# Turning attention probabilities by DMA instead of on TensorE, with scores three head pairs ahead

## What was changed

The probabilities stay with queries on partitions. The exponent is scaled by its bias; ScalarE rounds it to an fp16 hi half in three pieces (512, 512 and 484 columns), and GpSimd subtracts to get the lo half. SyncE then issues six DMA transposes per pair (three pieces, two halves), each 128x512 fp16 from SBUF to SBUF. They may start when U of the pair two before is done, as the turned tiles now have two buffers. TensorE computes scores three pairs ahead, and one step waits for all six transposes of its pair before its first U matmul. The two PSUM banks that held turned probabilities become banks for the text values and for turning the context. To make room in SBUF the projected queries go through DRAM and are loaded per batch. The order of the text and image work is shifted by some slots.

```diff
+        sp.wait_ge(job_hi, K)
+        sp.wait_ge(job_lo, K)
+        for s in range(2):
+            sp.dma_start(scr["q"][s], qT[s][:, :, :].rearrange("p m t -> p (m t)")).then_inc(q_stored, 16)
...
+    def load(self, sp, b):
+        for s in range(2):
+            for e in range(2):
+                h = slice(e * HD, (e + 1) * HD)
+                src = self.q[s].rearrange("p (m t) -> p m t", m=PAIRS)[h, :, b * NQ:(b + 1) * NQ]
+                sp.dma_start(self.tiles[b % 2][s][h, :, h], src).then_inc(self.loaded, 16)
...
     prob = m.sb("prob", [P, AUD])
-    PT = [m.sb(f"probT_{s}", [P, NCH, P], F16) for s in "hl"]
-    BD = [[m.sb(f"q_diag_{s}{i}", [P, PAIRS, P], F16) for s in "hl"] for i in range(2)]
+    prob_s = [[m.sb(f"prob_{s}{i}", [P, NCH * P], F16) for s in "hl"] for i in range(2)]
+    PT = [[m.sb(f"probT_{s}{i}", [P, NCH, P], F16) for s in "hl"] for i in range(2)]
+    BD = queries.tiles
...
     S = m.ps("S", [P, SB, 512])
-    PTb = m.ps("PT_bank", [P, 2, 512])
     Ub = m.ps("U_bank", [P, 512])
     M0 = m.ps("M0", [P, 512])
     M1 = m.ps("M1", [P, 512])
+    M2 = m.ps("M2", [P, 512])
+    M3 = m.ps("M3", [P, 512])
...
+    PIECES = (slice(0, 512), slice(512, 1024), slice(1024, AUD))
+    PT_LOADED = 32 * len(PIECES)
...
+        def turn_prob(r):
+
+            if r == 0:
+                sp.wait_ge(pad_zeroed, 4)
+            if r >= 2:
+                sp.wait_ge(u_ready, r - 1)
+            for n in range(len(PIECES)):
+                blocks, columns = slice(4 * n, 4 * n + 4), slice(512 * n, 512 * n + 512)
+                sp.wait_ge(psplit_hi, 3 * r + n + 1)
+                sp.dma_start_transpose(PT[r % 2][0][:, blocks, :], prob_s[r % 2][0][:, columns]).then_inc(pt_loaded[r % 2], 16)
+                sp.wait_ge(psplit_lo, 3 * r + n + 1)
+                sp.dma_start_transpose(PT[r % 2][1][:, blocks, :], prob_s[r % 2][1][:, columns]).then_inc(pt_loaded[r % 2], 16)
...
+            for p in range(PAIRS):
+                r = b * 8 + p
+                if r + 2 < LAST:
+                    turn_prob(r + 2)
...
+        def prob_lo(r):
+            if r >= 2:
+                pool.wait_ge(pt_loaded[r % 2], PT_LOADED * (r // 2))
+            hi, lo = prob_s[r % 2]
+            for n, c in enumerate(PIECES):
+                pool.wait_ge(psplit_hi, 3 * r + n + 1)
+                pool.tensor_tensor(lo[:, c], prob[:, c], hi[:, c], ALU.subtract).then_inc(psplit_lo, 1)
...
-        def turn_prob(r, j):
-            for c in range(4 * j, 4 * j + 4):
-                mm = pe.transpose(PTb[0:rows_of(c), j % 2, (c % 4) * P:(c % 4 + 1) * P],
-                                  prob[:, c * P:c * P + rows_of(c)], ident[:, :])
-            mm.then_inc(pt_ready, 1)
-
         def prob_ctx(r, parity, j):
-            pe.wait_ge(pt_lo, r * 3 + (j + 1))
+            if j == 0:
+                pe.wait_ge(pt_loaded[r % 2], PT_LOADED * (r // 2 + 1))
             for c in range(4 * j, 4 * j + 4):
                 n = rows_of(c)
-                mm = mm3(pe, Ub[:, 0:D], [t[0:n, c, :] for t in PT], [x[0:n, c, :] for x in ctx_s[parity]],
+                mm = mm3(pe, Ub[:, 0:D], [t[0:n, c, :] for t in PT[r % 2]], [x[0:n, c, :] for x in ctx_s[parity]],
                          c == 0, c == NCH - 1)
             if j == 2:
...
+        def next_scores(r, n):
+
+            if r < LAST:
+                b, p = divmod(r, PAIRS)
+                if n == 0:
+                    pe.wait_ge(fold_lo, r + 1)
+                    if r:
+                        pe.wait_ge(prob_ready, r)
+                if b and p == 0:
+                    pe.wait_ge(ctxt_lo, b * NPREP + (2 * n + 2))
+                scores(r, p, b % 2, n)
+
+        for r in range(3):
+            for n in range(SB):
+                next_scores(r, n)
...
                 prob_ctx(r, parity, 1)
                 prob_ctx(r, parity, 2)
-                if left and 1 <= p <= NPREP:
-                    pe.wait_ge(ctxt_lo, (b + 1) * NPREP + p)
                 text(b, p, parity)
-                if p < PAIRS - 1:
-                    turn_and_score(b, r + 1, p + 1, parity, left)
-                elif left:
-                    turn_and_score(b, r + 1, 0, 1 - parity, left)
+                next_scores(r + 3, 0)
+                if left:
+                    pe.wait_ge(fold_lo, (b + 1) * 8 + p + 1)
+                else:
+                    pe.wait_ge(ot_added, r + 1)
+                turn_u(r)
+                next_scores(r + 3, 1)
+                project_u(r, p)
+                next_scores(r + 3, 2)
...
+        def prob_exp(r):
             act.wait_ge(negmax_ready, r + 1)
+            if r:
+                act.wait_ge(psplit_lo, 3 * r)
             act.activation(prob[:, :], S[:, :, :].rearrange("p n f -> p (n f)")[:, 0:AUD], ACT.Exp, bias=negmax[:, 0:1],
-                           scale=1 / (SA * SA), accum_out=den[:, p % 2:p % 2 + 1]).then_inc(prob_ready, 1)
-
-        def prob_hi(r, j):
-            act.wait_ge(pt_ready, r * 3 + (j + 1))
-            each(pt_io(j), lambda s, d: split_hi(act, d[0], s, SP)).then_inc(pt_hi, 1)
+                           scale=1 / (SA * SA), accum_out=den[:, r % 4:r % 4 + 1]).then_inc(prob_ready, 1)
+
+        def prob_hi(r):
+            act.wait_ge(prob_ready, r + 1)
+            if r >= 2:
+                act.wait_ge(pt_loaded[r % 2], PT_LOADED * (r // 2))
+            for c in PIECES:
+                act.activation(prob_s[r % 2][0][:, c], prob[:, c], ACT.Copy).then_inc(psplit_hi, 1)
...
-                dve.tensor_scalar(negmax[:, :], top[:, :], -1 / (SA * SA), None, ALU.mult).then_inc(negmax_ready, 1)
-
-        def prob_lo(r, j):
-            dve.wait_ge(pt_hi, r * 3 + (j + 1))
-            each(pt_io(j), lambda s, d: split_lo(dve, d[1], s, d[0], SP)).then_inc(pt_lo, 1)
```

More of the change, by code:

```diff
@@ L135, in weight_rows, with project @@
     return w.rearrange("(k p) n -> p k n", p=P)
-def project(nc, m, a, scr, x, qT, ident):
+def project(nc, m, a, scr, x, ident):
+    qT = [m.sb(f"qT_{s}", [P, PAIRS, T], F16) for s in "hl"]
     xn = m.sb("xn_a", [P, TT, D])
@@ L425, in vector @@
         dve.tensor_scalar(gains[:, 0:1], gains[:, 0:1], 1.0, None, ALU.add)
-        dve.tensor_scalar(gains[:, 1:2], gains[:, 1:2], 1.0, 1 / (SP * SA), ALU.add, ALU.mult).then_inc(self.gain_ready, 1)
+        dve.tensor_scalar(gains[:, 1:2], gains[:, 1:2], 1.0, 1 / SA, ALU.add, ALU.mult).then_inc(self.gain_ready, 1)
 class AudioContext:
@@ L451, in __init__, with zero, prepare @@
         self.far = m.sb("far", [P, 2, TXT])
-def prepare(nc, m, a, scr, OT, audio, rel, first_load, ident):
+class QueryDiagonals:
+    def __init__(self, m, q):
+        self.tiles = [[m.sb(f"q_diag_{n}{i}", [P, PAIRS, P], F16) for n in "hl"] for i in range(2)]
+        self.q = q
+        self.zeroed = m.sem("q_diag_zeroed")
+        self.loaded = m.sem("q_diag_loaded")
+    def zero(self, pool):
+        for parity in range(2):
+            for s in range(2):
+                pool.memset(self.tiles[parity][s][:, :, :], 0.0).then_inc(self.zeroed, 1)
+    def load(self, sp, b):
+        for s in range(2):
+            for e in range(2):
+                h = slice(e * HD, (e + 1) * HD)
+                src = self.q[s].rearrange("p (m t) -> p m t", m=PAIRS)[h, :, b * NQ:(b + 1) * NQ]
+                sp.dma_start(self.tiles[b % 2][s][h, :, h], src).then_inc(self.loaded, 16)
+def prepare(nc, m, a, scr, OT, audio, rel, queries, first_load, ident):
     k_rows = m.sb("relk_rows", [NREL, 2, HD])
@@ L478, in _ @@
         first_load(sp)
+        sp.wait_ge(queries.zeroed, 4)
+        for b in range(2):
+            queries.load(sp, b)
         sp.wait_ge(ot_zeroed, 1)
@@ L488, in _ @@
     def _(pool):
+        queries.zero(pool)
         pool.memset(OT[:, :, :], 0.0).then_inc(ot_zeroed, 1)
@@ L525, in _, with cross_attention @@
         work.vector(dve)
-def cross_attention(nc, m, scr, qT, OT, audio, rel, context, ident):
+def cross_attention(nc, m, scr, OT, audio, rel, queries, context, ident):
     NPREP = NCH // 2
@@ L575, in cross_attention @@
     prob_ready = m.sem("prob_ready")
-    pt_ready, pt_hi, pt_lo = m.sem("pt_ready"), m.sem("pt_hi"), m.sem("pt_lo")
+    psplit_hi, psplit_lo = m.sem("psplit_hi"), m.sem("psplit_lo")
+    pt_loaded = [m.sem(f"probT_loaded{i}") for i in range(2)]
     u_ready, rden_ready, u_normed = m.sem("u_ready"), m.sem("rden_ready"), m.sem("u_normed")
@@ L629, in _, with store_scores, load_scores @@
         NAT0 = TI * D
-        def skew_scores(b, half):
-            n = 2 * b + half + 1
-            sp.wait_ge(ext_ready, 2 * n)
+        def store_scores(b, half):
+            sp.wait_ge(ext_ready, 2 * (2 * b + half + 1))
             sp.dma_start(scr["skew_r"][b, half], ext[half][:, :, :].rearrange("q m x -> q (m x)")).then_inc(ext_stored, 16)
-            sp.wait_ge(ext_stored, 16 * n)
+        def load_scores(b, half):
+            sp.wait_ge(ext_stored, 16 * (2 * b + half + 1))
             rows = scr["skew_r"][b, half]
```

(208 more changed lines are left out.)

99 lines of the change are left out of this document (35 added, 64 removed).

## What the kernel has to compute

```python
def stream(W_k, W_v, ctx):
    kh = _heads(ctx @ W_k)
    vh = _heads(ctx @ W_v)
    a = jax.nn.softmax(jnp.einsum('bihd,bjhd->bhij', q, kh) * SCALE, axis=-1)
    return jnp.einsum('bhij,bjhd->bihd', a, vh)
out = out + stream(Wk_ip, Wv_ip, ctx_i) * (jnp.tanh(alpha) + 1.0)
out = out + stream(Wk_ap, Wv_ap, ctx_a) * (jnp.tanh(beta) + 1.0)   # 16 heads, 64 queries, 1508 rows
```

## The kernel as it stood

| | |
|---|---|
| device time, median of 3 | 1933.12 us |
| the profiled execution's own time, and its span | 1939.24 us, 1937.5 us |
| TensorE busy, mean granted clock | 1790.9 us (92%), 0.971 |
| VectorE, ScalarE, GpSimd busy | 1359.0 us (70%), 821.4 us (42%), 332.8 us (17%) |
| TensorE busy in the 100 us from 600 | 98.45 us, at clock 1.00 |
| DMA queue q1 | 91207 packets, 92.84 MB, 15.7% of the 16 engines' span |
| GpSimd, one operation on two 128x512 fp32 tiles (in the self-attention) | 1043 ns |
| ScalarE, the exponent of one step (128x1508) | 1518 ns |

### Profiler output for the unedited kernel

The page is one execution under the profiler, slowest core; times in us unless marked ns, Lnnn a source line. Parts: engine busy times, 40 slices in busy tenths (PEclk is TensorE's granted clock), DMA queues, the critical chain, the costliest instruction groups (busy, mean ns, idle before and its releaser), DMA issues. The chain is left out here.

```text
span 1937.5 us, 35126 instructions
## 1 busy us (share of the span) xinstructions
PE 1790.9 (92%) x14237; PEld 1298.5 (67%) x14237; DVE 1359.0 (70%) x3183; ACT 821.4 (42%) x1665; POOL 332.8 (17%) x409
## 2 busy tenths in 40 slices
PE   1976999999999999999999999999999967979997
PEld 1635777777777777777777777777777745553454
DVE  3545868686777768686867778686867645864887
ACT  2734444444444444444444444444444441434432
POOL 0302202020211202020211102020201121710122
PEclk9997999999999999999999999999999987987999
DMA  4373111201111111102111111112110110020110
GB/s 118 96 214 139 31 50 28 67 25 52 43 39 46 36 51 28 59 19 67 42 39 47 32 52 31 50 27 67 28 50 11 31 46 12 2 66 17 33 50 22
DMA packets 91369, 95.08 MB, mean 49 GB/s; under 512 B 54938, under 2 KB 77670, under 8 KB 89160
## 3 DMA queue, kind: packets, MB, share of 16 engines
q1 hardware_dynamic: 91207, 92.84, 15.7%
HBM read 64.44 MB, written 28.38 MB: 48 GB/s over the span
## 5 line engine op out<-in xcount | busy, mean ns | idle before, releaser
L49 PE MATMUL U_bank<-ctx_h,probT_h 128*128 128x256 f16 (+1 forms) x1536 | 418.9, 273 | 0.0
L51 PE MATMUL U_bank<-ctx_h,probT_l 128*128 128x256 f16 (+1 forms) x1536 | 418.5, 272 | 0.0
L50 PE MATMUL U_bank<-ctx_l,probT_h 128*128 128x256 f16 (+1 forms) x1536 | 418.4, 272 | 0.0
L61 DVE SCALAR_TENSOR_TENSOR probT_l<-PT_bank,probT_h 128x512 f16<-128x512 f32 (+2 forms) x512 | 261.0, 551 | 68.0 <-ACT probT_h L56 67.0
L56 ACT ACTIVATE probT_h<-PT_bank 128x512 f16<-128x512 f32 (+2 forms) x512 | 223.2, 490 | 192.3 <-PE PT_bank L757 187.3
L1032 DVE TENSOR_REDUCE maxes<-S 128x1 f32<-128x512 f32 (+1 forms) x384 | 259.1, 675 | 60.1 <-PE S L51 60.1
L49 PE MATMUL S<-ctxT_h,q_fold_h 128*128 128x512 f16 (+1 forms) x768 | 288.9, 376 | 0.0
L50 PE MATMUL S<-ctxT_l,q_fold_h 128*128 128x512 f16 (+1 forms) x768 | 288.9, 376 | 0.0
L51 PE MATMUL S<-ctxT_h,q_fold_l 128*128 128x512 f16 (+1 forms) x768 | 288.6, 376 | 0.0
L959 ACT ACTIVATE prob<-S,negmax 128x1508 f32<-128x1508 f32 x128 | 194.3, 1518 | 122.9 <-DVE negmax L1037 121.8
L757 PE MATMUL PT_bank<-ident,prob 128*128 128x128 f32 (+1 forms) x1536 | 213.2, 275 | 27.5 <-DVE probT_l L61 24.6
(11 more groups left out here) (376 smaller groups left out, 3449.4 us busy)
## 6 DMA issues: line engine op xcount, KB each, us to landing
ctx_nat<-in_ctx SPq DMA_DIRECT2D x16, 1408.0 KB
skew_score_scratch<-rel_ext SPq DMA_DIRECT2D x32, 280.0 KB, 2.1
expert_f<-in_w SPq DMA_DIRECT2D x24, 256.0 KB, 3.5
kt_scratch<-KT SPq DMA_DIRECT2D x4, 1488.0 KB, 12.5
KT_b<-kt_scratch SPq DMA_DIRECT2D x16, 372.0 KB, 3.3
v_scratch<-v_out SPq DMA_DIRECT2D x11, 512.0 KB, 4.8
V_b<-v_scratch SPq DMA_DIRECT2D x16, 308.0 KB
rel_q<-skew_score_scratch SPq DMA_DIRECT2D x64, 77.0 KB, 2.5
```

The lines of the kernel that those rows point to most:

```text
L49: pe.matmul(out, lh, rh, start=first, stop=False)
L50: pe.matmul(out, lh, rl, start=False, stop=False)
L51: return pe.matmul(out, ll, rh, start=False, stop=last)
L61: return dve.scalar_tensor_tensor(out=lo, in0=src, scalar=scale, in1=hi, op0=ALU.mult, op1=ALU.subtract)
```

## Measured

The edit cost 9.2% of the run time.

The changed kernel takes 2110.47 us, the median of four runs (2104.33 to 2118.20), against 1933.88 us before (also of four runs): a ratio of 1.0921, with a 95% interval of 1.0878 to 1.0963. It is 177 us slower. The kernel before was timed again beside each set of experiments (1935.06 and 1934.82 us), and their ratios are to those times.

The account below looks back on a forecast made before the run. TensorE was taken as the limit: 1933 us less 168 us of transposes and 27 us of waits gives 1738 us, plus some 60 us for start, queries and context load: 1800 us predicted, between 1740 and 2200.

Parts of the forecast that it names:

- TensorE's share: Audio stream, TensorE the limit: dropping twelve fp32 transposes saves 1.31 us a step, 168 us over 128 steps, plus 27.5 us waits.
- the floor: Whole kernel: 1933 us less 168 us of transposes and 27 us of their waits, about 1738 us.
- the 60 us added to the floor: Whole kernel: some 60 us for a longer start, queries through DRAM, and the 1.4 MB context load sharing the queue.
- What is added lies beside TensorE if it keeps up.: Each step: work added on GpSimd, ScalarE and DMA runs beside TensorE, leaving a step of about 8.9 us.
- GpSimd's three subtractions are about 3.1 us a step: GpSimd, each step: three subtractions at 1043 ns each, on an engine 17% busy.
- The DMA estimate: SyncE's queue: six 128 KB transposes at plain rates of 113 to 133 GB/s need 5.9 to 6.9 us, under a step.
- The way named for a slower end: Transposes one after the other at 2.1 us each: step 12.6 us, time near 2200 us; slower had chance 0.45.
- scores three pairs ahead hide the latency: DMA transposes, each step: they have about a step and a half to land, so their latency is hidden.

## Looking back

### Why the prediction was wrong

The forecast was 1800 us; the kernel takes 2110.5 us against 1933.9 us before.

**TensorE's share was nearly right.** The twelve fp32 transposes were put at 1.31 us a step, the step at 10.46 us with and 8.9 us without them, and the floor at 1738 us. With VectorE's split of the context moved ahead of a wait and the DMA transposes left out, TensorE is 98% busy and the kernel takes 1792.3 us. A batch of eight steps then takes 77.9 us, against 88.1 us before, counted from one exponent to the one eight steps later (600.75 to 678.60, and 605.01 to 693.08). So the steps are longer on the whole than the one that was read, 11.0 and 9.7 us, and 1.28 us go from each. That 1792.3 us lies so near the 1800 us of the forecast is in part luck: the 60 us added to the floor were partly for a longer start, and the first exponent of the changed kernel comes at 174.5 us, no later than before (176.2 us).

**The step that failed: "What is added lies beside TensorE if it keeps up."** It was argued from busy shares (GpSimd 17% busy, ScalarE exchanging one copy for another) and not from the place of the new work in each engine's order. The main cause of the slowdown is that the new work of ScalarE and GpSimd lengthened a ring of in-order engines that TensorE waits for: 193.8 us of waits for the scaled U, and the lower clock after them. Moving one piece of VectorE's work out of that ring gave 204 us back. The engines form a ring: row maximum, exponent, hi half of the next folded queries, its lo half, context split, scaling of U, turn of U on TensorE, next scores, next maximum. ScalarE's copies of the probabilities into the fp16 hi half used to stand behind the folded queries; now 1.65 us of them stand ahead. GpSimd's subtraction, which makes the lo half, runs beside VectorE's context split (the fp32 context into its two fp16 halves) and takes it from 526 and 692 ns to 1044 and 1413 ns. From maximum to scaled U the chain went from 3.89 to 6.78 us in the steps compared; TensorE then waits 2.4 us, and after that wait a score matmul takes 0.63 us in place of 0.38 and starts 0.43 us after the one before in place of 0.22, as at the lower of the two clock levels, 1.2 GHz; over a whole step with such a wait the mean granted clock is 0.87. Moving the context split alone ahead of VectorE's wait for the folded queries gave 1906.9 us; moving the folded queries' half alone ahead of the hi copies gave 1940.2 us; leaving out nearly all of GpSimd's subtraction gave 1939.6 us.

On the interference the Trainium skill's page "SBUF — State Buffer", section "Who interferes with whom", says that VectorE's second port pair is GpSimd's too, under an exclusive lock, and that DMA contends with no compute engine. The traces agree in direction: the split is at 449 and 700 ns without the subtraction and unchanged at 1044 and 1413 ns without the DMA transposes. Whether it is a lock no run here shows.

**"GpSimd's three subtractions are about 3.1 us a step"** was near: they take 3.51 us in the step compared, and 1179 ns each in the mean. What was missing is their price for VectorE.

**The DMA estimate was a little short in rate, and left out what else waits in the queue.** Six transposes were put at 5.9 to 6.9 us from the rate of plain transfers. SyncE issues one every 1.31 us, so 7.9 us for six and 63 us for the 48 of a batch; its other issues of a batch, summed from its timeline, add about 13 us. That makes 76 us, nearly all of the 77.9 us in which TensorE can work a batch. In the changed kernel, at about 12.3 us a step (98.3 us a batch), the queue has slack, and leaving out the transposes saves only 64 us. With the split moved, it saves 115 us (1906.9 to 1792.3 us), some four fifths of them in one step per batch: there the load of the text probabilities stands behind six transposes, TensorE is idle for up to 5.1 us, and the step takes 15.0 us in the mean in place of 9.2. The extra 60 us on the floor held no such wait. The Trainium skill's page "Advanced Engine Details and Errata", section "X-Bar Transpose (TRN2)", says that such transposes are as fast as regular DMAs and expects 350 to 400 GB/s per core. Here 128 KB every 1.31 us are 100 GB/s, from SBUF to SBUF on one queue; the measurement decides.

**The way named for a slower end did not happen.** It had each transpose take 2.1 us alone, a step of 12.6 us and 2200 us. Transposes take 2.5 us from issue to landing, but overlap, and without them the kernel still took 2046.9 us. So the measured 2110.5 us lies inside the stated range, 1740 to 2200 us, by luck: its upper end was set for a cause that was not at work.

**That scores three pairs ahead hide the latency** was right for the transposes, as all first U matmuls together waited 3.1 us for them. It does not open the ring above, which goes through one set of score banks.

### What to carry to other kernels

When work moves to engines with time to spare, follow each engine's order around one step before adding up busy time: a 1.65 us copy placed ahead of a 0.36 us one that another engine waits for cost 170 us, while all DMA transposes cost 64 us beside it. Work that nothing waits for soon, here the context split, belongs in a gap that the engine has anyway, ahead of a wait rather than behind it. And count the issuing queue as an engine: six transposes hold SyncE for 7.9 us of a step, and once the ring was relieved one small load behind them made one step of a batch 5.8 us longer.

### What was not expected of the hardware

A DMA transpose of 128x512 fp16 holds SyncE's queue for about 1.27 us and the next follows after 1.31 us, while most plain DMAs take 0.3 to 0.6 us there. Beside GpSimd's fp32 subtraction, VectorE operations whose data is all in SBUF take twice as long or more (418 ns ahead of it and 1044 ns beside it, 692 and 1413 ns), while one beside it that reads PSUM and one SBUF operand (the lo half of the folded queries) kept its time, 425 ns before and 424 ns after. TensorE's 2.4 us of idle time was followed by score matmuls of 0.63 us, against 0.38 us before it, that is at 1.2 in place of 2.4 GHz.
